# A three-chain attention pipeline whose left-over batch becomes a fourth chain of the last three rounds

### What does this kernel compute?

```python
def align(h, t):                       # h = context (keys of layer 0), t: see the call below
    attn = softmax(h @ t.T)
    cat = concat([h, attn @ t], -1)
    return tanh(cat @ trans_W + trans_b) + h

def layer(q, k, v, i):                 # 4 heads of 64
    Q, K, V = relu(q @ Wq + bq), relu(k @ Wk + bk), relu(v @ Wv + bv)
    scores = Q_h @ K_h.T / 8           # keys whose sum is 0 are masked
    out = softmax(scores) @ V_h * query_mask
    return gamma * norm(out + q) + beta

x = align(t=ctx, h=x)                  # 64 x 256 x 256
q, k, v = x, ctx, ctx
for i in range(3):
    enc = layer(q, k, v, i)
    enc = leaky_relu(enc @ Wff[i] + bff[i], 0.2) + enc
    q = k = v = enc
```

### What was edited?

The left-over batch gets tiles of its own, a fourth set. Its first layer is a tenth unit at the end of round 18, its second at the end of round 19, its third at the end of round 20 (`JOINT` is 18). These three rounds are written out; the loop covers rounds 1 to 17. The batch is loaded ahead of the other next batches, its alignment opens in period 1 of round 18, and the alignments of the two batches that follow open one period later in that round. Rows of constants (which unit precedes which, what counts a semaphore has reached) move from formulas in place to fields of the unit.

```diff
-    ALONE = batches % CHAINS
+    FOURTH = CHAINS
+    JOINT = ROUNDS - LAYERS
...
         def sb3(name, shape, dt=F32):
-            return [sb(f"{name}_{c}", shape, dt) for c in "abc"]
+            return [sb(f"{name}_{c}", shape, dt) for c in "abcd"]
...
+        joint = [(it, l, c) for it in range(JOINT, ROUNDS) for l, c in
+                 [(l, c) for l in range(LAYERS) for c in range(CHAINS)] + [(it - JOINT, FOURTH)]]
...
                 def opened_at(k):
...
                     if k == 0:
                         return unit(it, 0, 2)
+                    if isinstance(it, int) and it == JOINT:
+                        if k == 1:
+                            return unit(it, 0, FOURTH)
+                        return unit(it + 1, 0, k - 2) if k in (2, 3) else None
                     return unit(it + 1, 0, k - 1) if k in (1, 2) else None
...
-                if k == 3:
+                if k >= 3:
                     step("align_add", closing)
...
             def rounds(it):
                 for l in range(LAYERS):
                     for c in range(CHAINS):
                         period(it, l, c)
+                if isinstance(it, int) and JOINT <= it < ROUNDS:
+                    period(it, it - JOINT, FOURTH)
...
             rounds(0)
-            with fori(0, ROUNDS - 2) as it:
+            with fori(0, JOINT - 1) as it:
                 rounds(it + 1)
-            rounds(ROUNDS - 1)
-            rounds(ROUNDS)
+            for it in range(JOINT, ROUNDS):
+                rounds(it)
             for c in range(2):
-                period(ROUNDS + 1, 0, c)
+                period(ROUNDS, 0, c)
...
+            load(unit(JOINT, 0, FOURTH))
             for c in range(CHAINS):
                 next_batch(0, c)
...
-            for c in range(CHAINS):
+            for c in range(CHAINS + 1):
                 dve.memset(ct_hi[c][:].bitcast(F32), 0.0).then_inc(pad_rd, 1)
                 dve.memset(ct_lo[c][:].bitcast(F32), 0.0).then_inc(pad_rd, 1)
```

More of the change, by code:

```diff
@@ L39 @@
     b: object
+    loads: object
+    stored: object
+    encoded: object
+    projected: object
 def build_program(nc, x_t, ctx_t, ctx_n, w_align, w_qkvf, columns, bv_row, identity, out_t):
@@ L49, in build_program @@
     ROUNDS = batches // CHAINS
-    ALONE = batches % CHAINS
+    FOURTH = CHAINS
+    JOINT = ROUNDS - LAYERS
     CTX_PAD = T_CTX + T_CTX % 2
     VH = DH + 1
-    assert D == 2 * P and S == 2 * P and DH == 64 and ALONE == 1 and T_CTX < P and ROUNDS > 3
+    assert D == 2 * P and S == 2 * P and DH == 64 and batches % CHAINS == 1 and T_CTX < P and JOINT > 1
     PER_ROUND = CHAINS * LAYERS
@@ L66, in sem3 @@
         def sem3(name):
-            return [sem(f"{name}_{c}") for c in "abc"]
+            return [sem(f"{name}_{c}") for c in "abcd"]
         wa_hi = sb("wa_hi", [P, 2 * DT, D], F32R)
@@ L202, in unit @@
-            n = it * PER_ROUND + (l * CHAINS + c)
-            return Unit(it, c, l, n, it * PER_ROUND + (l * CHAINS + c - CHAINS), it * CHAINS + c)
+            if not isinstance(it, int):
+                n = it * PER_ROUND + (l * CHAINS + c)
+                return Unit(it, c, l, n, it * PER_ROUND + (l * CHAINS + c - CHAINS), it * CHAINS + c, it + 1, it * CHAINS + c,
+                            it * (CHAINS * (LAYERS - 1)) + (l * CHAINS + c + 1),
+                            it * PER_ROUND + (1 if c == 2 else c + 2 - PER_ROUND))
@@ new lines, in unit @@
+            if it < 0 or it >= ROUNDS:
+                return None
+            fourth = c == FOURTH
+            if it < JOINT:
+                n = it * PER_ROUND + (l * CHAINS + c)
+                encoded = it * CHAINS * (LAYERS - 1) + (l * CHAINS + c + 1)
+            else:
+                n = JOINT * PER_ROUND + joint.index((it, l, c))
+                encoded = JOINT * CHAINS * (LAYERS - 1) + sum(1 for i in joint[:n + 1 - JOINT * PER_ROUND] if i[1] < LAYERS - 1)
+            if l == 0:
+                before = None
+            else:
+                before = unit(it - 1 if fourth else it, l - 1, c).n
@@ new lines, in unit @@
+            first = JOINT * CHAINS + CHAINS
+            b = first if fourth else it * CHAINS + c + (it > JOINT)
+            if fourth:
+                opened = (JOINT, 0, 1)
+            elif c == 2:
+                opened = (it, 0, 0)
+            else:
+                place = c + 1 + (it == JOINT + 1)
+                opened = (it - 1, place // CHAINS, place % CHAINS)
+            projected = None if it == 0 and c < 2 else unit_number(*opened) + 1
+            return Unit(it, c, l, n, before, b, 1 if fourth else it + 1, batches - 1 if fourth else it * CHAINS + c, encoded, projected)
@@ L205, in encoded, with unit_number @@
+        def unit_number(it, l, c):
+            return it * PER_ROUND + (l * CHAINS + c) if it < JOINT else JOINT * PER_ROUND + joint.index((it, l, c))
         def encoded(u):
-            if isinstance(u.it, int) and u.it == ROUNDS:
-                return ROUNDS * CHAINS * (LAYERS - 1) + u.l
+            if isinstance(u.it, int):
+                return unit(u.it - 1 if u.c == FOURTH else u.it, u.l - 1, u.c).encoded
             return u.it * (CHAINS * (LAYERS - 1)) + ((u.l - 1) * CHAINS + u.c + 1)
@@ L211, in projected_with @@
         def projected_with(u):
[L214 to L218, removed]
+            return u.projected
         def in_first_round(u):
@@ L241, in period @@
             def period(it, l, c):
+                k = l * CHAINS + c if c < FOURTH else PER_ROUND
                 def at(back):
-                    k = l * CHAINS + c - back
-                    return unit(it + k // PER_ROUND if k < 0 or k >= PER_ROUND else it, k % PER_ROUND // CHAINS, k % CHAINS)
+                    if isinstance(it, int):
+                        n = unit_number(it, l, c) - back if it < ROUNDS else batches * LAYERS + k - back
+                        if n >= batches * LAYERS or n < 0:
+                            return None
+                        if n >= JOINT * PER_ROUND:
+                            return unit(*joint[n - JOINT * PER_ROUND])
+                        return unit(n // PER_ROUND, n % PER_ROUND // CHAINS, n % CHAINS)
+                    i = k - back
+                    return unit(it + i // PER_ROUND if i < 0 or i >= PER_ROUND else it, i % PER_ROUND // CHAINS, i % CHAINS)
                 def opened_at(k):
@@ L249, in opened_at @@
                         return unit(0, 0, 1) if isinstance(it, int) and it == 0 else None
+                    if isinstance(it, int) and it >= ROUNDS:
+                        return None
                     if k == 0:
                         return unit(it, 0, 2)
+                    if isinstance(it, int) and it == JOINT:
+                        if k == 1:
+                            return unit(it, 0, FOURTH)
+                        return unit(it + 1, 0, k - 2) if k in (2, 3) else None
                     return unit(it + 1, 0, k - 1) if k in (1, 2) else None
@@ L256, in period @@
                     coming = None
-                k = l * CHAINS + c
                 opening, closing, closed = opened_at(k), opened_at(k - 1), opened_at(k - 2)
@@ L404, in next_batch, with store, last, between @@
                 load(unit(it + 1, 0, c))
-            def store(it, c):
-                u = unit(it, LAYERS - 1, c)
+            def store(u):
                 sp.wait_ge(enc_rd, u.n * DT + DT)
                 sp.dma_start(out_t[u.b].rearrange("(k p) s -> p k s", p=P), final[:]).then_inc(out_sent, 16)
+            def last(it, c):
+                return unit(it, LAYERS - 1, c)
+            load(unit(JOINT, 0, FOURTH))
             for c in range(CHAINS):
                 next_batch(0, c)
-            store(0, 0)
-            with loop_of(sp)(0, ROUNDS - 2) as it:
-                store(it, 1)
+            store(last(0, 0))
+            def between(it):
+                store(last(it, 1))
                 next_batch(it + 1, 0)
-                store(it, 2)
+                store(last(it, 2))
                 next_batch(it + 1, 1)
                 next_batch(it + 1, 2)
[L420 to L423, removed]
-            for c in range(CHAINS):
-                store(ROUNDS - 1, c)
-            store(ROUNDS, 0)
+                store(last(it + 1, 0))
+            with loop_of(sp)(0, JOINT - 1) as it:
+                between(it)
+            for it in range(JOINT - 1, ROUNDS - 2):
+                between(it)
+            store(last(ROUNDS - 2, 1))
+            store(last(ROUNDS - 2, 2))
+            store(last(ROUNDS - 1, 0))
+            for c in range(1, CHAINS + 1):
+                store(last(ROUNDS - 1, c))
             sp.wait_ge(out_sent, 16 * batches)
@@ L442, in align_scores @@
             def align_scores(u):
-                pe.wait_ge(batch_in[u.c], u.it * 48 + 48)
+                pe.wait_ge(batch_in[u.c], u.loads * 48)
                 pe.wait_ge(cthi_rd, u.b + 1)
@@ L659, in align_parts @@
             def align_parts(u):
```

(10 more changed lines are left out.)

### Where does the old version spend its time?

One profiled execution on the slowest core, in us unless ns is written; L12 is line 12 of the kernel. 1 busy time (PEld: TensorE's weight loads), 2 busy tenths in 40 slices (PEclk: granted clock), 3 DMA queues, 4 the chain that ended last, 5 costly groups with the idle time before them and its releaser, 6 DMA issues.

```text
span 2943.0 us, 73005 instructions
## 1 busy us (share of the span) xinstructions
PE 2842.8 (97%) x23552; PEld 2635.4 (90%) x23552; DVE 2189.5 (74%) x8029; ACT 1912.8 (65%) x5889; POOL 1094.4 (37%) x1540
## 2 busy tenths in 40 slices
PE   7999999999999999999999999999999999999985
PEld 6999999999999999999999999999999999999874
DVE  6777777777777777777777777777777777777763
ACT  4666666666666666666666666666666666666652
POOL 3343434343333434343343434343333334343321
PEclk9999999999999999999999999999999999999986
DMA  2000000000010000000010100000000101000000
GB/s 90 2 29 6 26 9 22 18 13 24 7 30 1 30 5 26 15 16 24 7 30 1 30 5 26 12 19 18 13 24 7 30 2 29 5 26 15 5 12 4
DMA packets 62461, 52.39 MB, mean 18 GB/s; under 512 B 20450, under 2 KB 62114, under 8 KB 62116
## 3 DMA queue, kind: packets, MB, share of 16 engines
q1 hardware_dynamic: 62116, 47.69, 5.4%
HBM read 30.89 MB, written 16.78 MB: 16 GB/s over the span
## 4 chain that ended last, share of the span: by engine, by line
PE 83%; DVE 13%; issue 3%; ACT 1%; DMA 0%; POOL 0%; SPq 0%; DVEq 0%; POOLq 0%; ACTq 0%
PE ps L614 17%; PE ps L432 13%; PE ps L433 11%; PE ps L434 11%; PE ps L598 9%; PE ps L579 9%; PE ps L624 4%; DVE res L937 3%; DVE nmax L904 2%; PE ps L504 2%; PE ps L516 2%; PE ps L536 2%; PE ps L456 2%; DVE bn L914 2%; PE ps L563 1%
## 5 line engine op out<-in xcount | busy, mean ns | idle before, releaser
L732 ACT ACTIVATE prob<-ps,nmax 128x256 f32<-128x256 f32 (+1 forms) x1536 | 518.7, 431 | 438.9 <-DVE nmax L904 438.9
L904 DVE TENSOR_REDUCE nmax<-ps 128x2 f32<-128x512 f32 (+1 forms) x768 | 392.4, 560 | 15.9 <-PE ps L579 15.3
L598 PE MATMUL ps<-ident,prob 128*128 128x128 f32 (+1 forms) x2560 | 311.8, 273 | 1.3 <-ACT prob L732 1.3
L598 PEld LDWEIGHTS ps<-ident,prob 128*128 128x128 f32 (+1 forms) x2560 | 286.8, 142 | 1.9 <-ACT prob L732 1.9
L796 POOL TENSOR_TENSOR std<-var,half 128x2 f32<-128x2 f32 x192 | 134.4, 700 | 369.0 <-DVE var L918 369.0
L894 DVE TENSOR_SCALAR none_keep<-any_keep 128x1 f32<-128x1 f32 x192 | 29.6, 154 | 310.8 <-ACT keep_row L717 310.8
L910 DVE COPY prob_t<-ps 128x512 f32<-128x512 f32 (+1 forms) x384 | 224.9, 599 | 39.3 <-PE ps L598 30.4
L432 PE MATMUL ps<-ln_hi,w_hi 128*128 128x256 f32 x768 | 242.4, 316 | 8.0 <-DVE ln_lo L966 8.0
L792 POOL TENSOR_TENSOR kt_a<-kt_raw,keep_row 128x77 f32<-128x77 f32 (+1 forms) x132 | 77.0, 604 | 439.8 <-ACT keep_row L717 431.0
L752 ACT ACTIVATE ff<-ps,cols 128x256 f32<-128x256 f32 x384 | 160.7, 470 | 104.7 <-PE ps L434 104.7
L792 POOL TENSOR_TENSOR kt_c<-kt_raw,keep_row 128x256 f32<-128x256 f32 (+1 forms) x126 | 73.0, 601 | 400.0 <-ACT keep_row L717 400.0
(11 more groups left out here) (246 smaller groups left out, 9168.9 us busy)
## 6 DMA issues: line engine op xcount, KB each, us to landing
out_t<-final SPq DMA_DIRECT2D x64, 256.0 KB, 2.2
xt_a<-in_x_t SPq DMA_DIRECT2D x22, 256.0 KB
xt_b<-in_x_t SPq DMA_DIRECT2D x21, 256.0 KB
xt_c<-in_x_t SPq DMA_DIRECT2D x21, 256.0 KB
prob_t<-in_w_qkvf SPq DMA_DIRECT2D x6, 512.0 KB, 3.9
ct_a<-in_ctx_t SPq DMA_DIRECT2D x22, 77.0 KB
cn_a<-in_ctx_n SPq DMA_DIRECT2D x22, 77.0 KB
ct_b<-in_ctx_t SPq DMA_DIRECT2D x21, 77.0 KB
```

The costliest lines, as they stand in the source:

```text
L598: mm = pe.transpose(bank2(j)[0:n, b, s * P:(s + 1) * P], prob[:, s, j, t:t + n], ident[:])
L732: act.activation(prob[:, s, j, 0:n], bank2(2 * s + j // 2)[:, j % 2, 0:n], ACT.Exp, bias=nmax[:, s, j:j + 1]).then_inc(p_rd, 1)
L904: dve.tensor_reduce(nmax[:, s, 2 * pair:2 * pair + 2], bank2(2 * s + pair)[:, :, 0:n], AX.X, ALU.max, negate=True).then_inc(max_rd, 1)
```

### What were the times without the change?

| what | before |
|---|---|
| time, median of 3 runs | 2942.08 us (2940.29 to 2944.67) |
| the profiled execution | 2944.87 us |
| its span | 2943.0 us |
| TensorE (PE) busy | 2842.8 us, 97% |
| VectorE (DVE) busy | 2189.5 us, 74% |
| ScalarE (ACT) busy | 1912.8 us, 65% |
| GpSimd (POOL) busy | 1094.4 us, 37% |
| chain that ended last | PE 83%, DVE 13%, issue 3%, ACT 1% |
| mean granted TensorE clock | 0.987 |

### What was expected?

TensorE was taken to bound the kernel until its last hundred microseconds. 2826.6 us plus three full periods, 44.7 us, plus two emptying periods, about 13 and 15.5 us (perhaps one less), gave some 2899 us, between 2889 and 2908.

### What happened to the run time?

New time over old: 0.9856, so faster.

| what | before | after |
|---|---|---|
| time, median | 2942.41 us | 2900.24 us (2898.15 to 2901.93) |
| ratio after / before | | 0.9856, 95% interval 0.9842 to 0.9871 |
| the profiled execution / its span | 2944.87 / 2943.0 us | 2900.23 / 2898.4 us |
| TensorE busy | 2842.8 us | 2827.7 us |
| mean granted TensorE clock | 0.987 | 0.998 |

What follows compares the result with a forecast made beforehand.

Steps and rivals of the forecast that it cites:

- three layers that wait on each other: In the remaining 116.4 us, after two periods with overlapping chains: three layers of one batch, TensorE busy 7.66 of 15 us.
- The gaps and the low clock of the lone layers go: At the kernel's end: three units move into full periods, TensorE work stays the same; 43 us less in all.
- Three full periods: After 2826.6 us, the left-over batch's three units each take a full period, 44.7 us together by the round.
- The first emptying period: First of two periods after the last projection: has no projection, about 13 us, estimated as 14.85 less part of it.
- The feed of the last unit: Second emptying period, from the end of the last product to the span's end: 15.5 us, perhaps one less.
- The alignment of the batch only moves to an earlier round: In the last rounds: alignment only moves earlier; more tiles to clear and three written-out rounds cost at most 1–2 us.
- The way to the other side: Shifted alignments and longer code stall the last rounds' 30 periods by 1.5 us each, about 2944 us; slower: chance 0.03.

### Why was the prediction right?

The main cause: in the kernel before, the second and third layer of the 64th batch ran with nobody beside them, and each waited step by step for itself. Their last products came 38.96 and 35.42 us behind the layer before. With other chains beside it a layer adds one period of the pipeline instead, 14.85 us when that is full and 14.71 us for the last one. That is 44.8 us on the path to the end. The profiled span fell by 44.6 us, and the time by 42.2 us, from 2942.4 to 2900.2 (ratio 0.9856). About 28 of the 42 us were those waits, and 14 the low clock that went with them. The forecast was 2899 us, between 2889 and 2908. It spoke of three layers that wait on each other; the first of them already overlapped with the last units of the other batches, and its products ended 11.6 us behind theirs, so only two paid.

- **The gaps and the low clock of the lone layers go.** Right, and the runs give the two sizes. With the dependencies kept and the waits filled with unread products, the mean clock of the lone part rose from 0.67 to 0.98 and the time fell by 14.0 us (ratio 0.9952, 0.9936 to 0.9969). The other 28 us of the gain, by the ratios, are waits that a higher clock doesn't shorten: the layers were still 33.6 and 29.9 us apart. With only the third layer left alone the kernel took 2922.2 us, 22.8 more than with none, and that layer ended 32.4 us behind the one before in place of 14.7; these 17.7 us are its price, so each lone layer paid for itself. Had the clock been the main cause, the filled run should have taken 2912 us or less; it took 2933.2.
- The Trainium skill's page "TensorE: Matmul & The Clock Gate", section "HAM oscillation — how this bites in real kernels", describes bursts of products with waits between them (for transfers there, for other engines here) that find the clock low again after the wait. The trace agrees: 48.94 us of work in 90 us, at a mean clock of 0.67, with the clock between 0.50 and 0.84 in stretches of 15 us. By the section "Terms" of that page of the Trainium skill the loss is about the throttled time times the missing share of the clock. As an estimate that is (1 - 0.67) x 90 = 29.7 us here. Measured were 14.0: TensorE was waiting for 41 of the 90 us, and the estimate counts these as if they had been work. TensorE's own busy time fell by 15.1 us with the change, which came nearer.
- **Three full periods, 44.7 us by the mean of a round.** Mis-sized by about 3 us. Full periods held (14.84 and 14.85 us near the end), but one of the three added is that of the batch's first layer, which has 16 last products in place of 32 and here no alignment beside it, and that one is short. The kernel before showed it already: the products of the batch's first layer ended at 2853.1 us, 11.6 us behind the period's end at 2841.46. After, it is the step from the last product of chain c to that of chain d, the left-over batch, in the rows of the last products' line (form, count, ns min/median/max, first and last start us):

```profile
L671 PE MATMUL ps<-v_c,prob_t x98: 218/275/275, 2439.7 to 2580.0; 128*128 128x65 f32 x82, 77*128 77x65 f32 x16
...
L671 PE MATMUL ps<-v_d,prob_t x16: 221/275/275, 2590.4 to 2592.1; 77*128 77x65 f32 x16
```

- From 2580.0 to 2592.1 are 12.1 us. So the last full period ended at 2868.2 us, where the forecast had 2871.3 (2826.6 and 44.7).
- **The first emptying period, about 13 us, a full one less part of the projection.** It took 14.7 us. Taking the projection out of it saved only 0.1 us, as the chain of waits after shows:

```profile
2868.89 0.86 DVE res L994 x4
2869.75 1.20 DVE nmax L961 x2
...
2871.81 1.20 DVE nmax L961 x2
...
2873.31 0.42 DVE z L1014
...
2873.87 0.67 PE ps L681 x4
2874.54 1.32 PE ps L655 x12
...
2876.49 0.48 DVE ln_hi L1020 x2
2876.98 0.68 DVE ln_lo L1023 x2
```

- Here VectorE (DVE) leads from the last product to the norm's input (z at 2873.31) and again from the turned norm to its parts; the room that the projection left on TensorE became a wait. The estimate took products out of a period without asking which chain was as long as they were.
- **The feed of the last unit, 15.5 us, perhaps one less at a higher clock.** 15.5 us (2882.9 to 2898.4). The one less did not come, since the clock was not up: its products ran mostly at the lower level, 0.21 us each against 0.12 in the period before, and the mean clock of that stretch was 0.64. In the kernel before with unread products in the waits, where the clock was up at its products, the same feed took 13.9 us.
- **The alignment of the batch only moves to an earlier round, and what is added costs a microsecond or two.** It held in the sum. By the ends of the last products, the first five periods of round 18 took 80.0 us in place of 74.4, and those of round 20 took 67.4 in place of 71.9, where the batch's alignment had been before: 1.2 us net.
- The mis-sized terms nearly cancel, 3.1 us early against 1.7 us for the first emptying period and one for the feed, so that the total came so close is in part luck. The sum is also one of places in the span, and a launch takes 1.8 us longer than its span (2900.23 against 2898.4); the forecast left that out.
- **The way to the other side**, stalls of 1.5 us in each of the last 30 periods, did not show: most periods of the second and third layers take 14.83 to 14.86 us there, as before. The five with the shifted alignments take 16.0 us each and cost 5.6 us in all, of which 4.5 come back in round 20. The spread over three rounds is not needed for it either: with all three layers in the last round the kernel took 2899.4 us.

### What carries over to other kernels?

When a left-over item runs alone through a pipeline made for several, its price is the distance between its dependent steps times the number of lone steps, and the gain of giving it company is that distance less one full period for each. In this kernel two places for it gave the same time, so where it is put matters little as long as the periods until its result are filled. Read both distances from the trace, one beside the other, and ask of each emptying period which chain it follows once the bottleneck engine has room. A low clock in such a stretch is not the whole loss: fill the waits with harmless work to see what it is worth alone, and keep each filling shorter than its wait (with twice the filling this kernel was 0.4% slower than with none).

### What was not expected of the hardware?

In the second layer of the 64th batch, the first that runs alone, GpSimd of the kernel before began the masked keys late, with nothing in the profile that it waited for (start us, us, engine, line, operation; idle time before, releaser):

```profile
2877.05 1.40 POOL L792 TENSOR_TENSOR kt_a<-kt_raw,keep_row 128x256 f32<-128x256 f32 x2 [8.84 <-issue]
...
2912.59 1.40 POOL L792 TENSOR_TENSOR kt_a<-kt_raw,keep_row 128x256 f32<-128x256 f32 x2 [6.19 <-ACT keep_row L717]
```

The chain before gives 2.45 us to "issue" (time in which the engine waited for nothing that the profile shows) ahead of the first row. With the waits of the lone layers filled with unread products it gives 2.67 us at the same place. At the second row, the batch's third layer, both chains have 0.09 us. In both traces one packet of 8 KB of queue q14, which the page calls an instruction queue, starts inside that gap (at 2875.51 us before, 2873.08 us with the filling), about 1 us behind the gap's start, and none does around the third layer's. That points to GpSimd waiting for its code; it was not tried.

An unread product of 128 x 256 in f32 took 0.43 us at full clock (20 products in 8.69 us, recorded as 40 passes), where one product in the f32r form takes 0.12 us in this kernel's projections.
